# The router stage of a two-layer kernel: turns two pairs ahead, x's turns over three PSUM banks, half of the low parts from a product with the negative identity, even tiles first

**Trace summary.** The page is one execution under the profiler, slowest core; times in us unless marked ns, Lnnn a source line. Parts: engine busy times, 40 slices in busy tenths (PEclk is TensorE's granted clock), DMA queues, the critical chain, the costliest instruction groups (busy, mean ns, idle before and its releaser), DMA issues.

```text
span 1122.0 us, 13371 instructions
## 1 busy us (share of the span) xinstructions
PE 1062.5 (95%) x4924; PEld 861.9 (77%) x4924; DVE 603.7 (54%) x1040; ACT 447.7 (40%) x801; POOL 608.7 (54%) x438
## 2 busy tenths in 40 slices
PE   5799999578998999999999999999999999999997
PEld 5677777455677988887778888888888888888886
DVE  5399999855884563578442442424424253242223
ACT  4454454342165656645342332233222332322232
POOL 1488997211032466122166776667766776767662
PEclk9899999788998999999999999999999999999999
DMA  9211221000011010005132222433224323232211
GB/s 312 97 56 50 65 57 38 1 1 1 0 38 39 1 39 30 1 1 221 40 115 100 77 71 78 147 148 113 72 104 155 117 108 101 76 108 90 87 55 38
DMA packets 24560, 85.49 MB, mean 76 GB/s; under 512 B 3168, under 2 KB 3824, under 8 KB 23728
## 3 DMA queue, kind: packets, MB, share of 16 engines
q1 hardware_dynamic: 22384, 80.45, 21.1%
q10 hardware_dynamic: 2112, 4.19, 1.0%
HBM read 74.85 MB, written 9.78 MB: 75 GB/s over the span
## 4 chain that ended last, share of the span: by engine, by line
PE 61%; DVE 1%; POOL 1%; issue 1%; ACT 0%; POOLq 0%
PE banks L331 20%; PE banks L332 20%; PE banks L333 20%; PE banks L326 1%; PE banks L1265 0%; POOL wgl L570 0%; DVE stat L1469 0%; PE banks L1274 0%; POOL gul L596 0%; DVE xres L1840 0%; POOL xtr L553 0%; ACT xn L684 0%; DVE xf L1727 0%; PE banks L1330 0%; DVE zf L1880 0%
## 5 line engine op out<-in xcount | busy, mean ns | idle before, releaser
L1851 DVE TENSOR_TENSOR hf<-banks,silu 128x512 f32<-128x512 f32 x132 | 91.3, 692 | 323.5 <-PE banks L333 322.3
L596 POOL TENSOR_TENSOR gul<-wst,guh 128x1280 fp32r<-128x1280 f32 x44 | 129.9, 2951 | 141.7 <-DVE guh L1734 135.8
L606 POOL TENSOR_TENSOR hl<-hf,hh 128x512 fp32r<-128x512 f32 x129 | 178.3, 1413 | 8.6 <-ACT hh L946 8.6
L988 PE MATMUL banks<-kv,strip 128*128 128x288 f32 x640 | 158.3, 411 | 4.1 <-POOL kv L496 4.1
L946 ACT ACTIVATE hh<-hf 128x512 fp32r<-128x512 f32 x132 | 83.6, 633 | 190.4 <-DVE hf L1851 190.4
L988 PEld LDWEIGHTS banks<-kv,strip 128*128 128x128 f32 x640 | 123.3, 193 | 38.8 <-issue 4.3
L944 ACT ACTIVATE silu<-banks 128x512 f32<-128x512 f32 x132 | 78.9, 598 | 167.0 <-PE banks L333 166.9
L331 PE MATMUL banks<-xf,guh 128*128 128x512 f32 x352 | 137.2, 390 | 0.8 <-POOL gul L596 0.8
L332 PE MATMUL banks<-xf,guh 128*128 128x512 f32 x352 | 137.0, 389 | 0.0
L333 PE MATMUL banks<-xf,gul 128*128 128x512 f32 x352 | 136.9, 389 | 0.0
L530 POOL TENSOR_TENSOR rstd<-vare,mhalf 128x2 f32<-128x2 f32 x32 | 26.2, 818 | 177.2 <-DVE vare L1478 177.2
(11 more groups left out here) (281 smaller groups left out, 2261.7 us busy)
## 6 DMA issues: line engine op xcount, KB each, us to landing
wst<-in_chunk_w SPq DMA_DIRECT2D x44, 960.0 KB, 4.8
strip<-toep SPq DMA_DIRECT2D x32, 256.0 KB, 3.1
xres<-in_x ACTq DMA_DIRECT2D x4, 1024.0 KB, 13.2
cin<-in_ctx SPq DMA_DIRECT2D x16, 256.0 KB, 5.1
xf_s<-xf SPq DMA_DIRECT2D x2, 2048.0 KB, 7.5
out<-xres SPq DMA_DIRECT2D x16, 256.0 KB, 2.1
xf<-xf_s SPq DMA_DIRECT2D x8, 512.0 KB, 5.8
mk<-hot_s SPq DMA_DIRECT2D x14, 256.0 KB
```

What stands on the lines that cost most here:

```text
L596: pool.tensor_tensor(gul[:, u, :], wst[:, u, 0:GU_W], f(guh[:, u, :]), ALU.subtract).then_inc(gul_ready, 1)
L606: pool.tensor_tensor(hl[:, u, s, :], hf[:, s, :], f(hh[:, u, s, :]), ALU.subtract)\
L988: mm = pe.matmul(dst, strip[:, h % 3, far:far + P], view(kv, h % 3, m * BATCH * PAIRS, [[PAIRS, BATCH], [1, PAIRS]]), start=m == 0, stop=m ...
L1851: dve.tensor_tensor(hf[:, s, :], banks[:, 7, :], silu[:, s % 2, :], ALU.mult).then_inc(mul_done, 1)
```

**Timings so far.**

| what | value |
|---|---|
| median of 3 runs (lowest to highest) | 1123.99 us (1122.95 to 1124.54) |
| the profiled execution: its time, its span | 1123.79 us, 1122.0 us |
| PE busy | 1062.5 us, 95% of the span |
| DVE, ACT, POOL busy | 603.7, 447.7, 608.7 us |
| mean granted TensorE clock over the span | 0.978 of full speed |

**Computes.**

```python
x = x + _L0_xattn_ref(ctx_2048, ctx_2048, _layernorm(x, axis=-1), ..., 8)
x = x + _L0_ffn_ref(_layernorm(x, axis=-1), L0_ffn_router_w, ...)
...
def _L0_ffn_ref(x, router_w, router_b, expert_w, expert_b):
    logits = xf @ router_w + router_b
    S = jax.nn.softmax(logits, axis=-1)
    G, idx = jax.lax.top_k(S.T, k)
    out = jnp.einsum('ekh,hd->ekd', tokens, expert_w) + expert_b
    ...
```

**Modification.** Six things are changed, all between the last head and the search. (1) `turn_o` is issued two pairs ahead instead of one. (2) The tiles are taken in the order `LOG_ORDER`, even tiles first, so that the first four turns and the statistics of the first pair come before the last head's products on DVE. (3) `turn_x` goes over three banks (4, 5, 6) instead of two, so that it waits for the low part of three tiles back; the expert product of tile 0 moves to bank 7. (4) For seven of the 16 tiles (positions 0, 2, ... 12) the low part is no longer DVE's subtraction: PE adds minus the high part to the bank by a product with the negative identity (`leave_low`), and ACT copies the rest out. (5) Logits and expert parts stand at other places of PE's queue, mostly one or two pairs later; nine instead of eleven expert parts come before the search. (6) A small subtraction for the bias (`ebx`) goes from DVE to POOL, and the negative identity `minus` is made once at the program's start.

```diff
+        LOG_ORDER = (0, 2, 4, 6, 1, 3, 5, 7, 8, 10, 9, 11, 12, 14, 13, 15)
+        LOW_ACT = tuple(range(0, TILES - 2, 2))
+        LOW_VEC = tuple(i for i in range(TILES) if i not in LOW_ACT)
...
+            pool.wait_ge(wB_high, 1)
+            pool.wait_ge(pr_pool, HEADS)
+            pool.tensor_tensor(ebx[32:64, :], ebb[32:64, :], f(ebx[32:64, :]), ALU.subtract).then_inc(wB_ready, 1)
+            pool.wait_ge(wB_ready, 2 + KB)
...
+            def low(i):
+                if i in LOW_ACT:
+                    act.wait_ge(xl_left, sum(p <= i for p in LOW_ACT))
+                    act.activation(turned(xtl, tile_of(i)), split(banks[:, 4 + i % 3, :]), ACT.Copy).then_inc(xtl_act, 1)
...
             for n in range(TILES // 2):
                 apply(n)
-                if n >= 4 and n % 2 == 0:
-                    logits_out((n - 4) // 2)
+                if n == 0:
+                    after(act, END_CONV)
+                if n == 6:
+                    logits_out(0)
+                if n > 0:
+                    low(2 * n - 2)
                 high(2 * n)
                 high(2 * n + 1)
-            logits_out(GROUPS - 2)
+            logits_out(1)
+            logits_out(2)
...
-            after(pe, END_CONV)
...
+            def turn_o(i):
+                if i < 4:
+                    pe.wait_ge(conv_out, HEADS // 2)
+                    pe.wait_ge(y_free, HEADS - 1)
+                elif i == 4:
+                    after(pe, END_CONV)
+                if i >= 2:
+                    pe.wait_ge(x_summed, i - 1)
+                turn(pe, i % 2, turned(qt, LOG_ORDER[i]), o_turned)
+            def turn_x(i):
+                pe.wait_ge(xn_ready, i + 1)
+                if i < 2:
+                    pe.wait_ge(y_free, HEADS)
+                elif i >= 3:
+                    low_made(pe, i - 3)
...
+            def leave_low(i):
+                if i in LOW_ACT:
+                    pe.wait_ge(xth_ready, i + 1)
+                    pe.matmul(split(banks[:, 4 + i % 3, :]), minus[:, :], turned(xth, LOG_ORDER[i]), start=False, stop=True,
+                              skip_group_check=True).then_inc(xl_left, 1)
...
-                if n < TILES // 2 - 1:
-                    turn_o(2 * n + 2)
-                    turn_o(2 * n + 3)
-                if n >= 3 and n % 2:
-                    logits((n - 3) // 2, 0)
-                elif n >= 4:
-                    by_token((n - 4) // 2)
-                    expert_parts(2)
+                if n + 2 < TILES // 2:
+                    turn_o(2 * n + 4)
+                    turn_o(2 * n + 5)
                 turn_x(2 * n)
                 turn_x(2 * n + 1)
-                if n >= 3 and n % 2:
-                    logits((n - 3) // 2, 1)
-                elif n >= 4:
+                if n in (1, 2, 3):
                     expert_parts(1)
-            by_token(GROUPS - 2)
-            logits(GROUPS - 1, 0)
-            logits(GROUPS - 1, 1)
+                if n in (4, 5):
+                    logits(0, 2 * n - 8)
+                if n == 6:
+                    logits(1, 0)
+                    logits(1, 1)
+                if n == 7:
+                    logits(1, 3)
+                    by_token(0)
+                leave_low(2 * n)
...
+            for k in range(KB):
+                logits(2, k)
+            by_token(1)
+            low_made(pe, TILES - 2)
+            low_made(pe, TILES - 1)
+            for k in range(KB):
+                logits(3, k)
+            by_token(2)
             expert_parts(2)
-            by_token(GROUPS - 1)
+            by_token(3)
...
+            for h in range(HEADS - 1):
+                contract(h)
             add_conv(0)
             add_conv(1)
+            pair(0)
+            contract(HEADS - 1)
+            after(dve, END_CONV)
```

More of the change, by code:

```diff
@@ L240, in build @@
             sem(n) for n in ("o_turned", "x_summed", "pair_stats", "pair_var", "pair_pow", "pair_rstd"))
[L241 removed]
+        xn_ready, xn_turned, xth_ready, xtl_act, xtl_vec, xl_left = (
+            sem(n) for n in ("xn_ready", "xn_turned", "xth_ready", "xtl_act", "xtl_vec", "xl_left"))
         lgt_out, lgt_copied, lg_out, yw_done, yw_copied = (
@@ L355, in build, with low_made @@
         END_D = [(ro_act, 2 * RHEADS), (ro_vec, 2 * RHEADS)]
+        LOG_ORDER = (0, 2, 4, 6, 1, 3, 5, 7, 8, 10, 9, 11, 12, 14, 13, 15)
+        LOW_ACT = tuple(range(0, TILES - 2, 2))
+        LOW_VEC = tuple(i for i in range(TILES) if i not in LOW_ACT)
+        def low_made(eng, i):
+            made = [sum(p <= i for p in ps) for ps in (LOW_ACT, LOW_VEC)]
+            if i in LOW_ACT:
+                eng.wait_ge(xtl_act, made[0])
+            else:
+                eng.wait_ge(xtl_vec, made[1])
         def batches(t):
@@ L673, in _, with tile_of @@
                     act.activation(rwc[:, :, 0:EXPERTS], rwf[:, :, :], ACT.Copy).then_inc(wB_high, 1)
-            after(act, END_CONV)
+            def tile_of(i):
+                return LOG_ORDER[i] if i < TILES else i % TILES
             def apply(n):
@@ L991, in _ @@
                 mm.then_inc(conv_done, 1)
-            after(pe, END_CONV)
-            def turn_o(t):
-                if t >= 2:
-                    pe.wait_ge(x_summed, t - 1)
-                turn(pe, t % 2, turned(qt, t), o_turned)
-            def turn_x(t):
-                pe.wait_ge(xn_ready, t + 1)
-                if t >= 2:
-                    pe.wait_ge(xtl_ready, t - 1)
-                turn(pe, 4 + t % 2, split(xn[:, t % GROUP, :]), xn_turned)
-            def logits(g, part):
-                if part == 0:
-                    pe.wait_ge(xtl_ready, GROUP * g + GROUP)
-                    if g > 0:
-                        pe.wait_ge(lgt_copied, g)
-                for k in (2 * part, 2 * part + 1):
-                    for half in (xth, xtl):
-                        mm = pe.matmul(banks[0:2 * EXPERTS, 2, :], rwc[:, k, :], turned_group(half, g)[:, k, :],
-                                       start=k == 0 and half is xth, stop=k == KB - 1 and half is xtl)
-                if part == 1:
+            def turn_o(i):
[7 more added lines that the diff above has]
+                turn(pe, i % 2, turned(qt, LOG_ORDER[i]), o_turned)
@@ new lines, in turn_x @@
+            def turn_x(i):
[5 more added lines that the diff above has]
+                for k in range(KB):
+                    mm = pe.matmul(banks[:, 4 + i % 3, k * P:(k + 1) * P], xn[:, i % GROUP, k * P:(k + 1) * P], ident,
+                                   start=k == 0, stop=k == KB - 1 and i not in LOW_ACT, is_transpose=True,
+                                   skip_group_check=True)
+                mm.then_inc(xn_turned, 1)
@@ new lines, in leave_low, with logits @@
+            def leave_low(i):
+                if i in LOW_ACT:
+                    pe.wait_ge(xth_ready, i + 1)
+                    pe.matmul(split(banks[:, 4 + i % 3, :]), minus[:, :], turned(xth, LOG_ORDER[i]), start=False, stop=True,
+                              skip_group_check=True).then_inc(xl_left, 1)
+            def logits(g, k):
+                if k == 0 and g > 0:
+                    pe.wait_ge(lgt_copied, g)
+                for half in (xth, xtl):
+                    mm = pe.matmul(banks[0:2 * EXPERTS, 2, :], rwc[:, k, :], turned_group(half, g)[:, k, :],
+                                   start=k == 0 and half is xth, stop=k == KB - 1 and half is xtl)
+                if k == KB - 1:
@@ L1037, in expert_parts @@
                         return
-                    dst = banks[:, 6 + i % 2, :]
+                    dst = banks[:, 7 - i % 2, :]
                     if k == 0:
@@ L1424, in _ @@
             dve.tensor_scalar(pick[32:33, :], same_e[32:33, :], 0.0, 1.0, ALU.mult, ALU.add).then_inc(pick_set, 1)
+            dve.tensor_scalar(minus[:, :], ident, -1.0, None, ALU.mult).then_inc(pick_set, 1)
             dve.wait_ge(kern_in, 32)
@@ L1433, in _, with contract @@
             after(dve, END_A)
-            for h in range(HEADS):
+            def contract(h):
                 u = h % 2
@@ L1451, in _, with add_conv @@
                                   X_AXIS, ALU.add).then_inc(conv_out, 1)
-            after(dve, END_CONV)
-            def add_conv(t):
-                dve.wait_ge(o_turned, t + 1)
-                dve.tensor_tensor(xres[:, t, :], xres[:, t, :], banks[:, t % 2, :], ALU.add).then_inc(x_summed, 1)
+            def add_conv(i):
+                dve.wait_ge(o_turned, i + 1)
+                t = LOG_ORDER[i]
+                dve.tensor_tensor(xres[:, t, :], xres[:, t, :], banks[:, i % 2, :], ALU.add).then_inc(x_summed, 1)
             def pair(n):
@@ L1468, in pair @@
                     rows = ret if TILES <= n < TILES + TILES // 2 else xres
-                    i = dve.bn_stats(stat6[:, s + j, :], rows[:, (2 * n + j) % TILES, :])
+                    tile = LOG_ORDER[2 * n + j] if n < TILES // 2 else (2 * n + j) % TILES
```

(1 more changed line is left out.)

49 lines of the change are left out of this document (28 added, 21 removed).

**Effect.** The edit saved 0.91% of the run time.

The changed kernel takes **1112.17 us** (median of four executions, 1110.02 to 1115.47) against 1123.47 for the kernel before, run beside it: a ratio of 0.9909, interval 0.9888 to 0.9929. Forecast were 1112.0 us and faster. The execution that was profiled is the longest of the four, 1115.47 us with a span of 1113.7.

A forecast was written before the change was run, and what follows sets the result against it. The prediction held that no engine is full and waits between engines set the router stage. 3.5 + 8.4 + 1.1 - 1.2 = 11.8 off 1123.8 gave 1112.0 us, own range 1108.5 to 1116, 8 in 10 range 1108.5 to 1119.

The forecast's parts named there:

- start (T1): From the last heads to T1, the end of the second pair's variance: forecast at 210.6, 3.5 us earlier.
- loop, T1 to T7: Second to eighth pair's variance end: rounds of 3.53 us set by DVE, 22.0 instead of 30.4, 8.4 us less.
- tail, T7 to softmax: From the eighth pair's variance end to the softmax's first step: 14.1 instead of 15.2 us, 1.1 us less.
- search: Search behind the softmax: same instructions, clock not foretold, change taken as 0 with bounds of minus and plus 2.2 us.
- given back behind the search: Two expert parts move into the loop behind the search: 1.2 us taken, bounds 0 and 1.4.
- First round: The loop's first round: longer than the later ones, because PE's turns run at 1.2 GHz after idling.
- T2: End of the loop's first round, DVE's low part and statistics: forecast at 214.9.
- those 3.22 us stand between the two heads: In the start: the first pair's sums and statistics now come before the last head, their turns in PE's idle 6.2 us.
- Signs: Variances 3.5 to 3.6 apart, clock 1.00 from 214, softmax near 246.7, ACT's wait for turns of x under 4 us.
- PE did not stay at 1.2 GHz: Rival: PE stays at 1.2 GHz through loop and tail, 1129.5 us; 5 in 100, milder form within 0.2% 8.
- ACT and PE did not fall into step: Rival in the loop: ACT and PE wait on each other, rounds of 4.5, 1117.8 us; 13 in 100.
- Two pairs ahead brings nothing: Rival in the loop: turns stand in one queue, rounds stay at 5.07, 1120.4 us; 4 in 100.

The follow-up runs named there:

- kernel 1: The changed kernel with all low parts as subtractions on DVE again: 1115.76 us, 0.9942 of the kernel before.
- kernel 3: The changed kernel with turns of x over two banks instead of three: 1114.93 us, 0.9929 of the kernel before.
- kernel 2: The changed kernel with turns of the convolution's output one pair ahead instead of two: 1127.43 us, 1.0042 of the kernel before.
- kernel 10: The changed kernel with turns one pair ahead and all low parts on DVE: 1122.03 us, 0.9989 of the kernel before.
- kernel 9: The changed kernel plus fourteen filler turns, two expert parts moved from the tail behind the Gram products and two more there: 1107.42 us, 0.9856 of the kernel before.
- kernel 4: The changed kernel with the first pair's sums and statistics behind the last head again, PE's first turns still ahead: 1113.26 us, 0.9913 of the kernel before.
- kernel 11: As kernel 4, with PE's first turns also behind the last head, as before the change: 1111.34 us, 0.9907 of the kernel before.
- kernel 5: The changed kernel with the tail's two expert parts put behind the last turning back of logits: 1112.99 us, 0.9906 of the kernel before.
- kernel 6: As kernel 5, with two more expert parts before the search's first count, 11 in all: 1109.30 us, 0.9878 of the kernel before.
- kernel 12: As kernel 9, with ACT's two copies to `cch` ahead of the last logits' copy: 1106.92 us, 0.9866 of the kernel before.

**Why the prediction was right, point by point.**

| term | forecast | measured |
|---|---|---|
| start (T1) | -3.5 | -3.0 (211.05); -3.4 counted from the second last head |
| loop, T1 to T7 | -8.4 | -8.2 |
| tail, T7 to softmax | -1.1 | -0.7 |
| softmax to first count | 0 | -0.5 |
| search | 0, bounds 2.2 either way | -2.0 |
| given back behind the search | +1.2, bounds 0 to 1.4 | +2.9 |
| sum | -11.8 | -11.5 (medians -11.3) |

The measured column is one pair of executions up to the end of that loop; to the end of the program this pair is only 8.3 apart, and what the clock did behind the loop is in no term. That the median came within 0.2 us of the forecast is in part luck: 1.7 more were given back than forecast, and the search, left at 0, gave 2.0.

- **Loop.** Right in size and cause. Rounds of 3.53, set by DVE: shown by kernel 1, where one more operation of DVE adds just its 0.6. ACT close behind: shown by kernel 3, where 0.81 of waiting in ACT's round lengthens it by 0.25. The forecast credits the two causes separately; the square of kernels 1, 2 and 10 shows that they are not separable.
- **First round.** Right in cause, for this order: 4.55 us, and 3.54 when PE's clock is kept up (kernel 9). But half clock alone does not make it long. In kernel 2 the first round is 3.53 at a clock of 0.50, because its first turns of x are done while DVE works on the last head. A window and PE's timeline of kernel 2:

```profile
202.00:216.00 14.00, 9.05 (x30) 6.58 (x31) 10.60 (x20) 7.20 (x11) 2.35 (x6) 0.50 0.00 1
```
```profile
204.03 1.94 PE L1042 MATMUL banks<-cst,xn 128*128 128x128 f32 x8 [3.92 <-DVE pr L1505]
```

  In the changed kernel these turns stand behind the third pair's turns, for which PE waits 6.96 us: two pairs ahead, the order that the loop needs, also keeps PE waiting here. T2 was forecast at 214.9 and came at 215.60, 0.45 of it from the later T1.
- **Start.** Right in size, wrong in cause. The step "those 3.22 us stand between the two heads" moves DVE's own work, which costs the same in either place: kernel 4 undoes it and loses nothing. What goes is waiting, and one operation: the 1.28 of the earlier trace rows goes by the early turns (kernel 11 against 4, 1.4), and 2.3 goes between the first two variances (16.82 - 14.53, kernel 11 against the kernel before). What stood there, in DVE's timeline of the kernel before:

```profile
208.87 0.68 DVE L1491 TENSOR_TENSOR ebx<-ebb,ebx 32x512 fp32r<-32x512 f32 x1
210.78 0.69 DVE L1456 TENSOR_TENSOR xres<-xres,banks 128x512 f32<-128x512 f32 x1 [1.23 <-PE banks L326]
```

  The bias subtraction took 0.68, and 1.23 was a wait for the second pair's turns. PE held these back for the bias itself: a wait for it (`pe.wait_ge(wB_ready, 2 + KB)`) stood ahead of them in PE's queue, and the first of the earlier trace rows shows PE idle for 3.29 us until DVE's `ebx` was done. The change moves that wait behind the second pair's turns of x. So the bias, once as work and once as a wait, was about 2 of the 2.3. The prediction prices it only as a cost on POOL; its sum leaves out the subtraction and the wait without saying why they go. Two pairs ahead has no part in it: kernels 2 and 10 go one pair ahead, and their start is 13.41 too. No kernel puts the bias back by itself, so this rests on the traces. And the early turns are no gain on the whole, since PE idles behind them at the price of 1.0 in the first round.
- **Tail.** 14.49 against 14.1 (the prediction's terms add up to 246.4 to 246.6, not 246.7); its chain is PE's, as forecast. The two parts that I counted in it stand in it, but taking them out shortens only the tail, not the way to the search (kernel 5).
- **Given back.** Mis-sized, and beyond its own bounds. I bounded it by the two parts' matmuls alone, and they do cost 1.4 (kernels 10 and 11); the clock that falls in the loop adds 1.5.
- **Search.** Left at 0 within bounds of 2.2, and 2.0 in fact. It has the same instructions in all kernels and goes by the clock. Its windows in the kernel before, in the changed kernel, and in kernel 6:

```profile
267.00:303.00 36.00, 33.38 (x123) 22.72 (x123) 28.86 (x172) 4.18 (x7) 0.00 (x0) 0.86 0.00 1
```
```profile
254.00:289.00 35.00, 31.75 (x125) 20.89 (x126) 29.45 (x175) 4.18 (x7) 0.00 (x0) 0.95 0.00 1
```
```profile
252.00:286.00 34.00, 30.26 (x124) 19.28 (x124) 29.07 (x173) 4.18 (x7) 0.00 (x0) 1.00 0.00 1
```

  At a mean of 0.86 it takes 35.50 us, at 0.95 33.48, at 1.00 33.04 (kernels 11 and 12 too: 33.05). It is 35.1 in kernels 1 and 10, which have the changed kernel's parts. Whether the kernel or the single execution that was profiled decides where the clock falls is not shown.
- **Signs.** The rounds, DVE's waits for high parts, the clock of 1.00 from 214 to the softmax and the softmax itself (247.77 for 246.7) came as described. ACT's wait for turns of x did not: 8.0, where under 4 was foretold, because the 5.8 at the start were not counted.
- **Rivals.** PE did not stay at 1.2 GHz. The rule of the Trainium skill ("TensorE: Matmul & The Clock Gate", Part 4: PE-mode transpose), that the full rate does not engage in transpose mode, is not borne out by this case: in kernel 9 turns alone, from 201 to 211, go with a granted clock of 1.00, and in kernel 11 turns alone, from 203 to 208, bring it back from 0.50 to 1.00. ACT and PE did not fall into step, but do with two banks. "Two pairs ahead brings nothing" was the wrong way round: without it no measurable gain is left (kernel 10).

**What to carry to other kernels.**

Before an engine is relieved of an operation, look what the relief puts into the queue of the engine that feeds it: here the product with the negative identity gains 3.0 us with the turns that DVE waits for issued two pairs ahead, and costs 3.5 with one pair. Look also at who waits for an operation that is moved: the bias subtraction was 0.7 us of DVE's time and held PE back for 3.3. Moving an engine's own work earlier gains nothing as long as that engine is never idle; only waits that go can be counted, and work pulled forward on another engine leaves a gap there which may cost its clock. Work that is put off to a place where PE has no gap costs its matmuls there, and the clock of that place has to be looked at besides: here 1.4 us where it stayed up, 2.9 where it fell.

**What the hardware showed that I had not expected.**

- Idle time did not lower the clock at once, nor after equal gaps at the same point: behind six filler turns PE was idle from 202.5 to 206.9 and the granted clock fell only near 208, when PE worked again; behind twelve products it was idle from 203.2 to 207.5 and the clock had fallen by 206.
- DVE's 128x256 subtraction with both operands in SBUF took 1.18 instead of 0.42 us when it began while POOL's subtraction of two SBUF tiles was running (244.05 to 246.56, kernel 9), and ended 0.28 behind it; with POOL's done before, it took 0.42 (kernel 12). The Trainium skill ("SBUF — State Buffer", Who interferes with whom) says that a DVE instruction with two SBUF inputs contends with a GpSimd instruction that reads SBUF, and calls the port pair that they share an exclusive lock. This trace agrees: 0.42 before DVE's end is 246.42, 0.14 ahead of POOL's end.
- DVE's first small step on the first pair's variance (L1537, 128x2) took 0.60 us in the changed kernel, from 202.62, while POOL's bias subtraction ran (201.95 to 203.20); in kernel 4, where it comes after that, it took 0.17. So the move to POOL was not quite free for DVE.
